# Rounding the feed-forward activations on ScalarE instead of VectorE

## The diff under test

The four casts from `act` to `act_hi` move from VectorE to ScalarE, as activations with Copy. ScalarE's order is now: gelu 0, gelu 1, rounding 0, windows 0 and 1, gelu 2, rounding 1, gelu 3, rounding 2, window 2, rounding 3, and then the copies of `attn_in` as before. VectorE forms the remainders 0, 1 and 2, adds `retrieved`, and forms remainder 3. The other engines' lists are the same.

```diff
--- before.py
+++ after.py
@@ -529,6 +529,21 @@
                     S.activation(tiles_of(h_all, i).rearrange("p (h s) d -> p h s d", h=2), by_half(3),
                                  ACT.Copy).then_inc(free[3], 1)
 
+                def up_act(n):
+
+                    half, part = divmod(n, 2)
+                    job = f"up{n}"
+                    wait_full(eng, job, i)
+                    S.activation(act[:, part, half * HALF:(half + 1) * HALF], bank[BANK_OF[job]][:, :],
+                                 ACT.Gelu, bias=up_b[:, part:part + 1]).then_inc(free[BANK_OF[job]], 1)
+
+                def round_act(n):
+
+                    half, part = divmod(n, 2)
+                    cols = slice(half * HALF, (half + 1) * HALF)
+                    wait_taken(eng, f"up{n}", i)
+                    S.activation(act_hi[:, part, cols], act[:, part, cols], ACT.Copy).then_inc(split_hi, 1)
+
                 def tanh(half):
                     if features:
                         job = f"hidden{half}"
@@ -553,17 +568,18 @@
                     for half in range(2):
                         copy_out(eng, halves(normed_t[2], half), f"ffn_in{half}", i)
                 if ffn:
-                    for n in range(4):
-                        half, part = divmod(n, 2)
-                        job = f"up{n}"
-                        if n == 2:
-                            later_windows(0, 1)
-                        wait_full(eng, job, i)
-                        S.activation(act[:, part, half * HALF:(half + 1) * HALF], bank[BANK_OF[job]][:, :],
-                                     ACT.Gelu, bias=up_b[:, part:part + 1]).then_inc(free[BANK_OF[job]], 1)
+                    up_act(0)
+                    up_act(1)
+                    round_act(0)
+                    later_windows(0, 1)
+                    up_act(2)
+                    round_act(1)
+                    up_act(3)
+                    round_act(2)
+                    later_windows(2)
+                    round_act(3)
                 else:
-                    later_windows(0, 1)
-                later_windows(2)
+                    later_windows(0, 1, 2)
                 if features:
                     for half in range(2):
                         copy_out(eng, halves(normed_t[1], half), f"attn_in{half}", i)
@@ -791,12 +807,6 @@
                 def act_part(ap, n):
                     half, part = divmod(n, 2)
                     return ap[:, part, half * HALF:(half + 1) * HALF]
-
-                def split_high(*which):
-                    for n in which:
-                        if ffn:
-                            wait_taken(eng, f"up{n}", i)
-                            V.tensor_copy(act_part(act_hi, n), act_part(act, n)).then_inc(split_hi, 1)
 
                 def split_low(*which):
                     for n in which:
@@ -830,12 +840,7 @@
                     mask_scores(0, "late")
                     mask_scores(1, "early")
                     mask_scores(1, "late")
-                split_high(0, 1)
-                split_low(0)
-                split_high(2)
-                split_low(1)
-                split_high(3)
-                split_low(2)
+                split_low(0, 1, 2)
                 if attend:
                     wait_full(eng, "retrieved_tok", i)
                     h = tiles_of(h_all, i - LAG_ATTEND).rearrange("p (h s) d -> p h s d", h=2)
```

## The program it belongs to

```python
h = _L0_tok_ref(x, emb, W, b)                    # gathered windows of 9 rows, a matmul, a bias
h = h + _L0_attn_ref(_layernorm(h), ...)         # features (tanh, cos, sin), causal sums

# _L0_ffn_ref(_layernorm(h), ...), xf is (16384, 64)
H = jax.nn.gelu(xf @ W1 + b1, approximate=False)             # 256 hidden channels
probs = jax.nn.softmax((H @ Wg + bg) / TEMP, axis=-1)        # 8 experts
assign = jnp.argmax(probs, axis=-1)
out = jnp.zeros_like(xf)
for e in range(Wd.shape[0]):
    y = H @ Wd[e] + bd[e]
    sel = (assign == e)[:, None]
    out = out + jnp.where(sel, probs[:, e:e + 1] * y, 0.0)
```

## Baseline

| | |
|---|---|
| median of three runs | 665.21 us (663.7 to 665.94) |
| span of the profiled execution | 661.4 us |
| PE busy | 577.5 us, 87% |
| VectorE (DVE) busy | 561.0 us, 85% |
| ScalarE (ACT) busy | 360.0 us, 54% |
| GpSimd (POOL) busy | 442.8 us, 67% |
| casts `act_hi <- act`, line 799, VectorE | 64, median 420 ns |
| remainders `act_lo`, line 805, VectorE | 64, mean 737 ns |
| gelus, line 562, ScalarE | 64, mean 695 ns |

### Its profile

How to read it: one execution, slowest core, us unless ns; L and a number is a source line. 1 busy time by engine, 2 the same in 40 slices (tenths; PEclk the granted TensorE clock), 3 DMA queues, 4 the chain that set the end, 5 groups by cost and what they waited for, 6 DMA issues and landing times.

```text
span 661.4 us, 10684 instructions
## 1 busy us (share of the span) xinstructions
PE 577.5 (87%) x3268; PEld 395.7 (60%) x3268; DVE 561.0 (85%) x1064; ACT 360.0 (54%) x595; POOL 442.8 (67%) x436
## 2 busy tenths in 40 slices
PE   3777799998999999898999999899999989887865
PEld 2445375756757575666757475676657566555544
DVE  3266789999999999999899999999998999997872
ACT  1545684755646475664647475564647566454230
POOL 6464536769586876859587776958687680917356
PEclk9999999999999999999999999999999999998898
DMA  5741313040323214031322304032231400000000
GB/s 153 207 144 29 116 43 103 17 113 30 87 72 85 74 25 134 0 104 54 87 71 58 100 16 118 25 87 71 71 88 32 127 3 14 1 16 1 16 17 16
DMA packets 32889, 43.42 MB, mean 66 GB/s; under 512 B 24423, under 2 KB 24679, under 8 KB 32871
## 3 DMA queue, kind: packets, MB, share of 16 engines
q0 software_dynamic: 10240, 37.76, 19.9%
q1 hardware_dynamic: 22630, 5.43, 3.5%
HBM read 38.98 MB, written 4.19 MB: 65 GB/s over the span
## 4 chain that ended last, share of the span: by engine, by line
POOL 31%; PE 25%; issue 20%; DVE 19%; ACT 3%; DMA 2%; POOLq 1%; DVEq 0%
POOL window L419 15%; PE bank L1002 5%; POOL add L446 4%; POOL add L448 4%; DVE scaled L736 4%; POOL rstd L435 3%; PE bank L1050 3%; PE bank L972 3%; PE bank L948 3%; PE bank L982 2%; DVE normed L739 2%; POOL key_lo L461 2%; DVE normed L738 2%; PE bank L1091 2%; DVE query_lo L713 2%
## 5 line engine op out<-in xcount | busy, mean ns | idle before, releaser
L419 POOL DMA_INDIRECT window<-in_emb,start x128 | 140.7, 1100 | 41.7 <-issue 39.7
L1002 PE MATMUL bank<-down_hi,act_hi 128*128 128x512 f32 x256 | 108.7, 425 | 22.8 <-DVE picked L751 22.2
L435 POOL TENSOR_TENSOR rstd<-variance,minus_half 128x8 f32<-128x8 f32 x32 | 53.9, 1686 | 96.7 <-DVE variance L730 96.7
L501 ACT ACTIVATE window_t<-bank 128x512 f32<-128x512 f32 (+1 forms) x156 | 87.4, 594 | 33.5 <-PE bank L972 33.4
L1002 PE MATMUL bank<-down_hi,act_lo 128*128 128x512 f32 x256 | 101.9, 398 | 0.0
L1002 PE MATMUL bank<-down_lo,act_hi 128*128 128x512 f32 x256 | 101.7, 397 | 0.0
L972 PE MATMUL bank<-ident,window 128*128 128x128 f32 (+1 forms) x640 | 93.3, 279 | 6.7 <-DMA window<-in_emb,start 3.7
L751 DVE TENSOR_TENSOR picked<-bank,weight 128x512 f32<-128x512 f32 x128 | 86.7, 688 | 12.5 <-PE bank L1002 7.8
L446 POOL TENSOR_TENSOR add<-picked 128x512 f32<-128x512 f32 x64 | 88.4, 1381 | 7.9 <-DVE picked L751 7.9
L972 PEld LDWEIGHTS bank<-ident,window 128*128 128x128 f32 (+1 forms) x640 | 75.8, 144 | 21.7 <-DMA window<-in_emb,start 4.4
L1002 PEld LDWEIGHTS bank<-down_hi,act_hi 128*128 128x128 f32 x256 | 48.5, 190 | 53.0 <-issue 38.4
(11 more groups left out here) (148 smaller groups left out, 1165.7 us busy)
## 6 DMA issues: line engine op xcount, KB each, us to landing
out_h<-result SPq DMA_DIRECT2D x16, 256.0 KB
window<-in_emb,start POOLq DMA_INDIRECT x128, 3.9
picked<-in_wd SPq DMA_DIRECT2D x2, 256.0 KB
picked<-in_bd SPq DMA_DIRECT2D x16, 2.0 KB
picked<-in_conv_w SPq DMA_DIRECT2D x1, 144.0 KB
conv_wt<-in_conv_w SPq DMA_DIRECT2D x1, 128.0 KB
picked<-in_w SPq DMA_DIRECT2D x2, 64.0 KB
x_rows<-in_x SPq DMA_DIRECT2D x1, 64.0 KB, 1.9
```

The costliest lines, as they stand in the source:

```text
L419: eng.indirect_dma_start(out=window[:, t, 0:WINDOW], out_offset=None, in_=emb, in_offset=bass.IndirectOffsetOnAxis(ap=start8[:, t:t + 1], ...
L435: G.tensor_tensor(rstd[s][:, :], variance[s][:, :], minus_half[:, :], ALU.pow)\
L501: S.activation(window_t[0:rows, k, half * HALF:(half + 1) * HALF], bank[BANK_OF[job]][0:rows, :], ACT.Copy).then_inc(free[BANK_OF[job]], 1)
L1002: last = T.matmul(bank[b][:, :], a[:, k, cols], w[:, k, :], start=(k == 0 and n == 0), stop=(k == 1 and n == 2))
```

## Expected

The prediction took the loop through ScalarE, PE and VectorE to bound the pass, not VectorE's busy share. About 14 full passes at +1.25 us: 665.2 + 17.5 - 1 = 681.7 us; predicted 682 us, range 669 to 690.

## Timing with the edit

The kernel now needs 0.7% more time.

| | before | with the change |
|---|---|---|
| median, runs on one chip | 664.8 us (663.7 to 665.94, 4 runs) | 669.28 us (668.41 to 670.66, 4 runs) |
| ratio, 95% interval | 1 | 1.007 (1.0048 to 1.0091) |
| length of a full pass | 37.75 us | 38.10 us |

The kernel is 0.7% slower. I had forecast 682 us, so the direction was right and the loss of 17 us was nearly four times too large. The time lies at the very edge of my range of 669 to 690 us, and counted at 2% the outcome is "same", to which I had given 0.08, and not "slower", which had 0.81. A second comparison, with both kernels side by side on one chip, gave a ratio of 1.0073 (1.0048 to 1.0097).

What follows compares the result with a forecast made beforehand.

Steps and rivals of the forecast that it cites:

- the loop closes through ScalarE and PE: From base VectorE works unbroken to the pick releasing PE's expert 7, next up projection and ScalarE's gelus; pass grows 1.2 to 1.3 us.
- VectorE's 2.9 us: Time of four casts leaving VectorE per pass, claimed to become idle time before the retrieved transposes and the gate's logits.
- The delay of `retrieved`: On ScalarE: four copies of 0.6 us, 2.4 us together, less 1.13 us idle before normed_t, leaving about 1.3 to 1.5 us.
- What PE absorbs at expert 2: PE's wait for VectorE at expert 2, 0.18 us, taken off PE's delay of 1.4 us before the bias matmul.
- each pass was put at +1.25 us: Claimed growth of every full pass, from an estimate of about 1.2 to 1.3 us.
- about 14 full passes: Number of full passes in the sum, each at +1.25 us, together +17.5 us.
- the last passes give back 1 us: At the kernel's end, the last pass, without attention, may give back 1 us.
- The way to a faster kernel: Rival: ScalarE's idle 1.13 us nearly hides the copies; 14 passes at -0.5 us give 658 us; faster had 0.11.
- The other bound of that rival: Loop stays with VectorE and PE; removing the casts frees at most the 0.18 and 0.35 us of two waits.

## Looking back

### Why the direction was right and the loss three to four times too large

The change makes the kernel slower because ScalarE's four roundings stand in its list ahead of the copies of `normed_t`, the load of the exponential table and the copy of `retrieved`, and PE, which works in order, stands still until `retrieved` is there. In a full pass that copy starts 0.79 us later, counted from the start of `base` on VectorE (its sum of `h_all` and the experts' biases); 0.44 us of this vanish in a wait for VectorE that falls away, and the pass grows from 37.75 to 38.10 us. The measured loss was 4.5 us (669.28 against 664.8 us), ratio 1.007. Most of it is this growth: from the first `base` to that of the last full pass, twelve passes later, the profiles show 452.68 us before and 457.01 us after, 4.3 us. The kernel before with four such copies added, and VectorE untouched, has the same pass of 38.10 us: this shows that the copies on ScalarE are the cause of the longer pass.

The steps of the forecast:

- That the loop closes through ScalarE and PE, and that VectorE's 2.9 us buy nothing but idle time before the add of `retrieved` and the gate's logits: right in the main. The first gelu starts 16.10 us after `base` before and 16.08 us after the change, so the delay goes round the whole loop. The new waits are 0.43 and 0.60 us; VectorE's busy time fell by only 0.84 us. With the casts left out and no roundings anywhere, the pass fell by only 0.46 us.
- The delay of `retrieved`, put at 1.3 to 1.5 us: too large, 0.79 us measured. I took four copies at the recorded length of a like instruction, about 0.6 us each, 2.4 us together. Less 1.13 us of idle time that gives 1.27 us, so that even my own terms ended at the lower bound. Instructions of ScalarE overlap in the records: a rounding lasts 0.63 to 0.66 us, but the next instruction starts 0.52 or 0.53 us after its start. In ScalarE's list the four copies add 2.0 us, not 2.4: in the kernel before, the window copy ahead of `normed_t` starts 19.41 us after `base` (312.29 us), and with the 0.48 us that such a copy takes to the next start (319.54 to 320.02 us in the changed kernel) ScalarE is ready at 19.89 us, and with the change `normed_t` starts at 21.89 us. And ScalarE, whose copy of `normed_t` started at 21.13 us before, had been ready for 1.24 us, not for the 1.13 us of the row, as the next instruction could have started before the recorded end. 2.00 less 1.24 us are 0.76 us, and the copies of `normed_t`, the load and the copy of `retrieved` took 0.03 us more than before.
- What PE absorbs at expert 2, put at 0.18 us: too small, 0.44 us measured. The 0.18 us were the idle time on PE's row, which is counted from the end of a matmul that overlaps with the next. The row of the weight load at the same place said 0.54 us, and the starts of the transpose and of expert 2 lay 0.46 us apart, against 0.02 us with the change.
- So each pass was put at +1.25 us and measured at +0.35 us. These two terms, 0.6 and 0.26 us, are nearly the whole of the difference. I also took about 14 full passes where there are 13, which is 1.25 us of the sum.
- That the last passes give back 1 us: right, though by a single profile each. From the last full pass's `base` to that of the last pass the profiles show 89.97 us before and 89.04 us after; to the end of the execution they give back 0.9 us, and 0.5 us in a second profile of the changed kernel.
- The way to a faster kernel was that ScalarE's idle time hides the copies. It hides two in a full pass: with two roundings on ScalarE and two on VectorE the pass is 37.30 us and the ratio 0.9931 (0.9908 to 0.9955). The other bound of that rival, that the casts' removal frees at most 0.5 us a pass, came out: 0.46 us. The third costs 0.29 us per pass (ratio 0.997), the fourth 0.51 us, and it is this one that makes the change a loss.

The overlap of ScalarE's instructions is also in the Trainium skill (ScalarE: Activation LUTs, section "What ACT_TABLE_LOAD costs"): an activation with immediate operands takes 186 ns + 0.833 ns for each element, and back-to-back ones overlap by about 93 ns. For 512 elements that is an estimate of 613 ns, or 520 ns each in a row. The trace agrees: the roundings are 0.63 to 0.66 us long, and 0.52 or 0.53 us lie between their start and the next. The Trainium skill says as well (Perfetto Trace Analysis, the note at its head) that for judging how close a kernel is to its peak matmul busy time is a bad metric, "because matmuls are pipelined". It says nothing of idle time; here the hold of 0.44 us, which PE's row shows as 0.18 us, points the same way.

The loss outside these passes shows the same cause once more. In the first feed-forward pass ScalarE has less slack. Its rows, from the kernel before and from a second profile of the changed kernel, both at a granted clock of 1.00 there:

```profile
84.14 1.27 ACT L562 ACTIVATE act<-bank,up_b 128x512 f32<-128x512 f32 x2 [0.40 <-PE bank L990]
...
87.48 0.60 ACT L501 ACTIVATE window_t<-bank 128x512 f32<-128x512 f32 x1
88.17 1.08 ACT L493 ACTIVATE normed_t<-bank 128x512 fp32r<-128x512 f32 x2
```

```profile
85.54 1.27 ACT L537 ACTIVATE act<-bank,up_b 128x512 f32<-128x512 f32 x2 [0.40 <-PE bank L995]
...
91.35 1.13 ACT L493 ACTIVATE normed_t<-bank 128x512 fp32r<-128x512 f32 x2
```

Before, `normed_t` starts 0.21 us after ScalarE is ready (87.48 + 0.48 us), so of 2.0 us of copies about 1.8 us are left: from the first gelu to `normed_t` it took 4.03 us before and 5.81 us after, to `base` 20.07 and 21.89 us. With the four copies added it is 21.88 us, with no rounding anywhere 20.06 us, and with three roundings on ScalarE 21.37 us. So the profiles place the loss at 1.8 us in the first feed-forward pass and 4.3 us in the twelve passes behind it, less 0.5 to 0.9 us in the last ones, 5.2 to 5.6 us together. The medians give 4.5 us, with 3.2 to 6.0 us by the interval.

What stays open is the time ahead of the first gelu: 84.1 us in the kernel before and 85.5 to 88.6 us in the seven other profiles, though the lists are the same there but for two fills with zero in the kernel that leaves the rounding out. The profile of the kernel before is an early one: its span of 661.4 us is below those of the 32 executions of this kernel that were timed beside the experiments (661.5 to 666.2 us). With so few profiles this is no measure of the change.

### What to carry to other kernels

Work moved to the engine with the lowest busy share is free only as far as that engine waits just ahead of what others need next: here two of four copies fitted a gap of 1.2 us, and the fourth turned a gain into a loss. Move it piece by piece, and look at the first instruction behind the moved ones that another engine waits for. For such sums take the distance between starts, not recorded lengths or idle times: a hold of 0.44 us stood as 0.18 us on the matmul's row and as 0.54 us on the weight load's. Whether the roundings could stand behind the copy of `retrieved` was not tried.

### What the runs showed of the hardware

VectorE's casts cost 2.9 us in a pass, but its busy time fell by only 0.84 us (34.80 to 33.96 us). The remainders grew by 1.2 us. The rest of the gap was not traced in full, but casts and remainders overlapped in the records before, so that their lengths count more than the engine's busy time. Groups by line over two full passes, before and after:

```profile
L805 DVE TENSOR_TENSOR act_lo<-act,act_hi 128x512 fp32r<-128x512 f32 x8 | 5.5, 683 | 0.2
```

```profile
L815 DVE TENSOR_TENSOR act_lo<-act,act_hi 128x512 fp32r<-128x512 f32 x8 | 7.8, 1019 | 0.2
```

The long one stands beside a sum of GpSimd:

```profile
322.14 1.42 POOL L476 TENSOR_TENSOR result<-expert_out,base 128x512 f32<-128x512 f32 x1 [0.25 <-POOL expert_out L449]
322.36 1.75 DVE L815 TENSOR_TENSOR act_lo<-act,act_hi 128x512 fp32r<-128x512 f32 x1
```

Before the change the operation beside that sum was a cast, and it was the one drawn out, to 1.50 us where the median of all casts is 0.42 us. So in both kernels the operation beside this sum is the long one; it cost the pass nothing, since VectorE waited later in it. That the two engines hinder each other is only argued from these rows.

The granted clock of the start differs from profile to profile, though the instructions ahead of the first feed-forward pass are the same in the kernels compared here. Between 20 and 25 us it was 1.00 (2.4 GHz) in the kernel before and 0.69 on average, so in part at 1.2 GHz, with the added copies; PE had stood idle for 1.15 us before its transposes at 19.20 us in the former, and for 1.56 us before those at 20.11 us in the latter. The first convolution's 20 matmuls took 4.51 and 6.43 us. In one other profile, with three roundings on ScalarE, they took 6.13 us, and these two are the latest at the first gelu, 88.6 and 88.4 us against 84.1 to 87.1 us in the other six.
